# Grouped-query attention: keys projected once per batch as two half-width matmuls, halves moved by DMA

### Which function is being tuned?

```python
# HIDDEN 128, 16 key/value heads of 64, two query heads on each; float32
qkv = inputs @ W_qkv
q = qkv[..., :Q_DIM]...; k = qkv[..., Q_DIM:Q_DIM + KV_DIM]...; v = qkv[..., Q_DIM + KV_DIM:]...
scores = einsum('bhqd,bhkd->bhqk', q, repeat(k, 2)) / sqrt(64) + alibi_bias
attn = softmax(where(causal, scores, -inf), axis=-1)
out = einsum('bhqk,bhkd->bhqd', attn, repeat(v, 2))
return out.transpose(...).reshape(B, S, Q_DIM) @ W_out
```

### Which lines change?

For each batch the two key projections of 512 columns with a 128-wide weight become two matmuls with a 64-wide weight, one into partitions 0 to 63 (first 512 tokens), one into 64 to 127 (second 512), which count as one projection. ScalarE and VectorE write each half by an instruction of its own, and four DMAs per batch copy the missing halves of high and low part across partitions. There are three projections per batch instead of four; in a long chunk the second query projection stands in step 2 (before: step 3), the keys in step 4 directly after the values (before: steps 5 and 6, after the scores).

```diff
-    PROJ_PLAN = {0: {3: 0}, 1: {3: 1, 5: 2, 6: 3}}
+    PROJ_PLAN = {0: {3: 0}, 1: {2: 1, 4: 2}}
@@ sync
+        def twin_keys(g, b):
+            sp.wait_ge(sem("proj_lo"), 6 * g + 3 * b + 3)
+            for keys in (k_hi[b], k_lo[b]):
+                part = keys[:, :].bitcast(F32)
+                sp.dma_start(part[HEAD:P, 0:CH], part[0:HEAD, 0:CH]).then_inc(sem(f"k_twinned{b}"), 16)
+                sp.dma_start(part[0:HEAD, CH:S], part[HEAD:P, CH:S]).then_inc(sem(f"k_twinned{b}"), 16)
...
         with sp.Fori(0, KV_HEADS - 2) as g:
+            twin_keys(g + 1, 0)
             load_v(g + 1, 0)
+            twin_keys(g + 1, 1)
             load_qk(g + 2)
             load_v(g + 1, 1)
             load_wo(g + 1)
@@ ScalarE, proj_hi
             else:
-                A(k_hi[b][:, cs], src, ACT.Copy).then_inc(sem("proj_hi"), 1)
+                A(k_hi[b][0:HEAD, 0:CH], src[0:HEAD, :], ACT.Copy)
+                A(k_hi[b][HEAD:P, CH:S], src[HEAD:P, :], ACT.Copy).then_inc(sem("proj_hi"), 1)
@@ VectorE, proj_lo
             else:
-                V.tensor_tensor(k_lo[b][:, cs], src, k_hi[b][:, cs].bitcast(F32), ALU.subtract).then_inc(sem("proj_lo"), 1)
+                V.tensor_tensor(k_lo[b][0:HEAD, 0:CH], src[0:HEAD, :], k_hi[b][0:HEAD, 0:CH].bitcast(F32), ALU.subtract)
+                V.tensor_tensor(k_lo[b][HEAD:P, CH:S], src[HEAD:P, :], k_hi[b][HEAD:P, CH:S].bitcast(F32), ALU.subtract).then_inc(sem("proj_lo"), 1)
@@ TensorE
         def proj(gg, n, b, dst=bank[7]):
-            i = n % 4
-            MM(dst, wq[:, :] if i < 2 else wk[:, :], ch(H0, 2 * b + i % 2), start=True, stop=True).then_inc(sem("proj_done"), 1)
+            i = n % 3
+            if i < 2:
+                MM(dst, wq[:, :], ch(H0, 2 * b + i), start=True, stop=True).then_inc(sem("proj_done"), 1)
+                return
+            for half in range(2):
+                last = MM(dst[half * HEAD:(half + 1) * HEAD, :], wk[:, :], ch(H0, 2 * b + half), start=True, stop=True)
+            last.then_inc(sem("proj_done"), 1)
...
+        def project(gg, k, n):
+            if n == 0:
+                pe.wait_ge(sem("wqk_loaded"), 32 * gg + 64)
+            pe.wait_ge(sem("proj_lo"), 6 * gg + 6 + n)
+            pe.wait_ge(sem("acc_added"), 1 + 4 * gg + k)
+            proj(gg + 1, n, k // 2)
...
                     if s % 2 == 0 and not (first and k == 0 and s == 0):
                         values_pair(gg, k, s)
+                    n = proj_at(k, s, last)
+                    if n is not None and s == 4:
+                        project(gg, k, n)
                     tiles = tiles_at(gg, k, s, last)
                     if k % 2 and s == 0 and tiles:
-                        pe.wait_ge(sem("proj_lo"), 8 * gg + (8 if k == 1 else 12))
+                        pe.wait_ge(sem("proj_lo"), 6 * gg + (6 if k == 1 else 9))
+                        pe.wait_ge(sem("k_twinned1" if k == 1 else "k_twinned0"), 64 * gg + (64 if k == 1 else 128))
                     for ng, nk, i, T in tiles:
                         scores(ng, nk, i, T)
...
+                    if n is not None and s != 4:
+                        project(gg, k, n)
```

More of the change, by code:

```diff
@@ L83, in program @@
     wq = sb("wq", [P, 2 * HEAD])
-    wk = sb("wk", [P, 2 * HEAD])
+    wk = sb("wk", [P, HEAD])
     wo = sb("wo", [P, P])
@@ L221, in first_tiles @@
         return [T for T in (2 * t - 16, 2 * t - 15) if 0 <= T < FIRST_TILES]
-    PROJ_PLAN = {0: {3: 0}, 1: {3: 1, 5: 2, 6: 3}}
+    PROJ_PLAN = {0: {3: 0}, 1: {2: 1, 4: 2}}
     def proj_at(k, s, last):
         n = PROJ_PLAN[k % 2].get(s)
-        return None if last or n is None else 4 * (k // 2) + n
+        return None if last or n is None else 3 * (k // 2) + n
     def tiles_at(gg, k, s, last):
@@ L321, in _ @@
         sp.dma_start(wq[:, :], w_qkv[:, 0:P]).then_inc(sem("wqk_loaded"), 16)
-        for r in range(2):
-            sp.dma_start(wk[:, r * HEAD:(r + 1) * HEAD], w_qkv[:, KCOL:KCOL + HEAD]).then_inc(sem("wqk_loaded"), 16)
+        sp.dma_start(wk[:, :], w_qkv[:, KCOL:KCOL + HEAD]).then_inc(sem("wqk_loaded"), 16)
         sp.dma_start(wo[:, :], w_out[0:P, :]).then_inc(sem("wo_loaded"), 16)
         sp.dma_start(wv, w_qkv[:, KCOL + KV_HEADS * HEAD:]).then_inc(sem("wv_loaded"), 16)
[L326 to L330, removed]
         def load_qk(g):
-            sp.wait_ge(sem("proj_done"), 8 * g)
+            sp.wait_ge(sem("proj_done"), 6 * g)
             sp.dma_start(wq[:, :], w_qkv[:, bass.ds(g * P, P)]).then_inc(sem("wqk_loaded"), 16)
-            for r in range(2):
-                sp.dma_start(wk[:, r * HEAD:(r + 1) * HEAD], w_qkv[:, bass.ds(g * HEAD + KCOL, HEAD)]).then_inc(sem("wqk_loaded"), 16)
+            sp.dma_start(wk[:, :], w_qkv[:, bass.ds(g * HEAD + KCOL, HEAD)]).then_inc(sem("wqk_loaded"), 16)
+        def twin_keys(g, b):
[4 more added lines that the diff above has]
+                sp.dma_start(part[0:HEAD, CH:S], part[HEAD:P, CH:S]).then_inc(sem(f"k_twinned{b}"), 16)
         def load_v(g, b):
@@ L345, in load_wo @@
             sp.dma_start(wo[:, :], w_out[bass.ds(g * P, P), :]).then_inc(sem("wo_loaded"), 16)
+        twin_keys(0, 0)
+        twin_keys(0, 1)
         load_qk(1)
+        v_view = v_all.rearrange("p t (h d) -> p t h d", d=HEAD)
+        for b in range(B):
+            sp.wait_ge(sem("v_copied_act"), 8 * b + 8)
+            sp.wait_ge(sem("v_copied_dve"), 8 * b + 8)
+            sp.dma_start(v_head[b][:, :, :], v_view[:, 8 * b:8 * b + 8, 0, :]).then_inc(sem(f"v_loaded{b}"), 16)
         with sp.Fori(0, KV_HEADS - 2) as g:
+            twin_keys(g + 1, 0)
             load_v(g + 1, 0)
+            twin_keys(g + 1, 1)
             load_qk(g + 2)
@@ L352, in _ @@
             load_wo(g + 1)
+        twin_keys(KV_HEADS - 1, 0)
         load_v(KV_HEADS - 1, 0)
+        twin_keys(KV_HEADS - 1, 1)
         load_v(KV_HEADS - 1, 1)
@@ L570, in proj_hi @@
         def proj_hi(gg, n, b, src=bank[7]):
-            act.wait_ge(sem("proj_done"), 8 * gg + n + 1)
-            i = n % 4
+            act.wait_ge(sem("proj_done"), 6 * gg + n + 1)
+            i = n % 3
             cs = slice((i % 2) * CH, (i % 2) * CH + CH)
@@ L592, in _ @@
             A(v_all[:, t, 0:CH], bank[4 + (2 * t) % 3], ACT.Copy).then_inc(sem("v_copied_act"), 1)
-            if t < 8:
-                proj_hi(0, t, t // 4, bank[7 if t % 2 else 3])
+            if t < 6:
+                proj_hi(0, t, t // 3, bank[7 if t % 2 else 3])
             if t:
@@ L901, in proj_lo @@
         def proj_lo(gg, n, b, src=bank[7]):
-            dve.wait_ge(sem("proj_hi"), 8 * gg + n + 1)
-            i = n % 4
+            dve.wait_ge(sem("proj_hi"), 6 * gg + n + 1)
+            i = n % 3
             cs = slice((i % 2) * CH, (i % 2) * CH + CH)
@@ L936, in _ @@
             V.tensor_copy(v_all[:, t, CH:2 * CH], bank[4 + (2 * t + 1) % 3]).then_inc(sem("v_copied_dve"), 1)
-            if t < 8:
-                proj_lo(0, t, t // 4, bank[7 if t % 2 else 3])
+            if t < 6:
+                proj_lo(0, t, t // 3, bank[7 if t % 2 else 3])
             for T in first_tiles(t):
@@ L960, in body @@
                     if c == 1 and s == 0 and not last:
-                        proj_lo(gg + 1, 4 * (k // 2), k // 2)
+                        proj_lo(gg + 1, 3 * (k // 2), k // 2)
                     if s == 2 and not (first and k == 0):
@@ L1260, in _ @@
         pe.sem_inc(sem("wout_done"), 1)
-        pe.wait_ge(sem("wqk_loaded"), 48)
+        pe.wait_ge(sem("wqk_loaded"), 32)
         for t in range(NT):
@@ L1277, in _ @@
                     pe.wait_ge(sem("norm_out"), nth(5) + NC)
-                proj(0, t, t // 4, bank[7 if t % 2 else 3])
-            elif t < 10:
-                pe.wait_ge(sem("proj_lo"), t - 1)
+                proj(0, t, t // 3, bank[7 if t % 2 else 3])
+            elif t == 8:
+                pe.wait_ge(sem("proj_lo"), 6)
+                pe.wait_ge(sem("k_twinned0"), 64)
             for T in first_tiles(t):
@@ L1341, in body @@
                             pe.wait_ge(sem("wo_loaded"), 16 * gg + 16)
[L1342 to L1349, removed]
+                        project_out(4 * gg + k - 1, 6 * gg + 6 + (0 if last else (0, 1, 3, 4)[k]))
+                    if n is not None and s != 4:
+                        project(gg, k, n)
         heads(pe, body)
@@ L1353, in _ @@
         values(STEPS * KV_HEADS - 1, 3, 7, 4 * KV_HEADS - 1, 0)
-        project_out(4 * KV_HEADS - 1, 8 * KV_HEADS)
+        project_out(4 * KV_HEADS - 1, 6 * KV_HEADS)
         norm(6)
```

### What did one profiled run look like?

One profiled execution on the slowest core, in us unless ns is written; L12 is line 12 of the kernel. 1 busy time (PEld: TensorE's weight loads), 2 busy tenths in 40 slices (PEclk: granted clock), 3 DMA queues, 4 the chain that ended last, 5 costly groups with the idle time before them and its releaser, 6 DMA issues.

```text
span 1628.7 us, 26190 instructions
## 1 busy us (share of the span) xinstructions
PE 1547.9 (95%) x7190; PEld 883.9 (54%) x7190; DVE 1086.9 (67%) x2444; ACT 988.1 (61%) x2063; POOL 453.2 (28%) x653
## 2 busy tenths in 40 slices
PE   8798899999999999999999999999999989999996
PEld 4344245666666666666666666666666554344442
DVE  5736776777777777777777677777776565564555
ACT  4254566666667666766676666666766454654443
POOL 3400003443334334344344343433443400000000
PEclk9999899999999999999999999999999999999998
DMA  3000000000000000000000000000000200000000
GB/s 101 0 0 1 0 7 11 7 19 12 6 11 18 6 11 6 18 11 6 11 16 8 11 6 18 11 6 11 14 10 8 50 1 0 1 1 0 0 1 26
DMA packets 56073, 18.99 MB, mean 12 GB/s; under 512 B 43896, under 2 KB 55520, under 8 KB 56032
## 3 DMA queue, kind: packets, MB, share of 16 engines
q1 hardware_dynamic: 53392, 17.07, 4.1%
q10 hardware_dynamic: 2640, 1.41, 0.3%
HBM read 9.04 MB, written 1.05 MB: 6 GB/s over the span
## 4 chain that ended last, share of the span: by engine, by line
PE 79%; DVE 9%; ACT 5%; issue 4%; POOL 1%; DMA 0%; DVEq 0%; SPq 0%; ACTq 0%; POOLq 0%
PE bank L1308 16%; PE bank L1295 13%; PE scores_ps L1255 10%; PE scores_ps L1256 8%; PE bank L1244 7%; PE scores_ps L1408 5%; PE bank L1384 3%; PE bank L1408 3%; PE bank L1316 2%; PE bank L1272 2%; ACT AR L584 2%; PE scores_ps L1097 1%; DVE AR L923 1%; PE scores_ps L1205 1%; DVE AR L959 1%
## 5 line engine op out<-in xcount | busy, mean ns | idle before, releaser
L452 POOL TENSOR_SCALAR AR<-AR,rowinv 128x640 f32<-128x640 f32 (+7 forms) x512 | 376.5, 748 | 645.8 <-DVE rowinv L930 645.4
L923 DVE CUSTOM_DVE_ANT_0 AR<-scores_ps,AR 128x640 f32<-128x640 f32 (+7 forms) x512 | 370.4, 755 | 142.7 <-PE scores_ps L1256 134.8
L584 ACT ACTIVATE AR<-AR,negmax 128x640 f32<-128x640 f32 (+7 forms) x512 | 392.1, 769 | 10.0 <-DVE negmax L923 9.1
L1295 PEld LDWEIGHTS bank<-consts,AR 128*128 128x128 f32 x2304 | 264.3, 141 | 153.9 <-issue 96.2
L1295 PE MATMUL bank<-consts,AR 128*128 128x128 f32 x2304 | 326.8, 276 | 12.1 <-DVE AR L959 9.4
L614 ACT ACTIVATE AR<-bank 128x512 f32<-128x512 f32 (+3 forms) x384 | 187.2, 488 | 235.1 <-PE bank L1295 233.6
L1308 PE MATMUL bank<-AR,v_head 128*64 128x512 f32 (+3 forms) x1536 | 290.1, 498 | 0.0
L959 DVE COPY AR<-bank 128x512 f32<-128x512 f32 (+3 forms) x384 | 211.4, 551 | 103.6 <-PE bank L1295 102.6
L1255 PE MATMUL scores_ps<-k_hi,qA 128*128 128x512 f32 (+3 forms) x384 | 154.3, 402 | 7.7 <-DVE negmax L923 7.7
L1308 PEld LDWEIGHTS bank<-AR,v_head 128*64 128x64 f32 x1536 | 93.2, 136 | 114.5 <-issue 95.3
L1255 PE MATMUL scores_ps<-k_hi,qB 128*128 128x512 f32 (+3 forms) x384 | 140.3, 365 | 0.0
(11 more groups left out here) (271 smaller groups left out, 1946.8 us busy)
## 6 DMA issues: line engine op xcount, KB each, us to landing
v_head<-AR SPq DMA_DIRECT2D x32, 256.0 KB, 2.9
AR<-in_L_attn_hidden_states SPq DMA_DIRECT2D x4, 256.0 KB, 4.4
wq<-in_L_attn_W_qkv SPq DMA_DIRECT2D x16, 64.0 KB, 1.8
wk<-in_L_attn_W_qkv SPq DMA_DIRECT2D x32, 32.0 KB, 1.7
wo<-in_L_attn_W_out SPq DMA_DIRECT2D x16, 64.0 KB, 1.7
out<-AR SPq DMA_DIRECT2D x4, 256.0 KB, 2.5
AR<-in_L_wmod SPq DMA_DIRECT2D x2, 384.0 KB, 5.2
AR<-in_L_ffn_expert_w SPq DMA_DIRECT2D x1, 768.0 KB
```

The lines of the kernel that those rows point to most:

```text
L452: g.tensor_scalar(probs[c][j][h], probs[c][j][h], rowinv[:, 8 * c + i:8 * c + i + 1], 1.0, ALU.mult, ALU.mult).then_inc(sem("probs_ready"), 1)
L584: A(probs[c][j][h], biased[i % 2][:, 0:width[c][j]], ACT.Exp, scale=-1.0, bias=negmax[:, 8 * c + i:8 * c + i + 1], accum_out=rowsum[:, 8 * ...
L923: V.tensor_tensor_reduce(out=biased[i % 2][:, 0:n], in0=sp_[:, 0:n], in1=bias_tab[h][:, S - n:S], scale=-HEAD ** -0.5, scalar=3e38, op0=AL ...
L1295: t = nc.tensor.transpose(bank[4 + h][:, j * P:(j + 1) * P], probs[c][j][h][:, s * P:(s + 1) * P], ident)
```

### What were the times without the change?

| | |
|---|---|
| median of 3 runs | 1630.54 us (1627.4 to 1631.42) |
| the profiled execution's own time, and its span | 1630.46 us, 1628.7 us |
| TensorE busy | 1547.9 us (95%) |
| VectorE busy | 1086.9 us (67%) |
| ScalarE busy | 988.1 us (61%) |
| GpSimd busy | 453.2 us (28%) |
| chain that ended last | TensorE 79%, VectorE 9%, ScalarE 5%, issue 4% |
| granted TensorE clock, mean | 0.985 |

### Did it help?

Slower: a run takes 3.8% more time than it did.

The kernel became slower: 1692.68 us median (1690.92 to 1694.19) against 1629.09 us (1627.4 to 1631.42) before in the same series; the ratio is 1.0385, 95% interval 1.0368 to 1.0402. The forecast was 1664 us, 1640 to 1682: the right direction, outside its range.

The account below looks back on a forecast made before the run. TensorE was taken to set the end, 95% busy. Per long chunk +1.3 + 0.7 - 0.85 = +1.15 us, times 30 is +35, less about 2 in the prologue: 1664 us, range 1640 to 1682.

Parts of the forecast that it names:

- first wait: Step 4's second set of transposes waits for VectorE's copy, with the query moved to step 2: about 1.3 us per long chunk.
- second wait: Step 5 to 6: VectorE's copy comes after two reductions and now two key subtractions; taken as 0.7 us per long chunk.
- the saving: Two full-width key projections become one pair, freeing TensorE time that counts in full: about 0.85 us per batch, 25 us in all.
- the prologue: Part before the loop's long chunks: about 2 us taken off the forecast sum there.
- The way to the other side: ScalarE and VectorE order work differently, neither wait appears, 25 us saved remain: 1605 us; faster by over 0.3% given 0.12.

### Why was the prediction wrong?

The main cause of the slower time is the new place of the second query's projection, step 2 instead of step 3 of a long chunk. With this alone, all else as before, the kernel took 1671.9 us, +43; with it alone undone the changed kernel fell from 1692.7 to 1657.2. Most of what remains is the keys' second subtraction in step 4: with one subtraction instead of two it fell further to 1630.8.

The prediction said that TensorE sets the end, so that its new waits, and TensorE time taken away, count in full. For the waits that held: the period of a long chunk grew by 2.15 us, 30 times that is 64.5 us, and 63.6 were measured. For the time taken away it did not.

Its first wait was 1.3 us: the projection in step 2 brings step 3's copy, without which TensorE can't transpose into that bank again, behind ScalarE's halves and VectorE's subtractions. The chain from the projection to the copy's end was forecast at 4.39 us and took 4.40; the loss was 1.40: the 1.3 of waiting, and 0.1 because the second four of the torn block took 0.59 us to the values, where half of the whole block had taken 0.49. This step was right.

Its second wait, 0.7 us at step 6 behind the keys' two subtractions, measured 0.98. The mechanism was right, and its own estimate from the old trace had been 4.8 - 3.8 = 1.0; it took 0.7 without giving a reason. That term is short by 0.28 x 30 = 8 us.

The step that failed is the saving: "about 0.85 us per batch, 25 us in all". It took two projections off and one on, each at its full 0.85. The pair does cost 0.86 behind the values, and the projection of step 5 is worth its full time (left out alone: -27.1 us). But that of step 6 stood between the last scores of an 896-wide tile and the first of the 1024-wide tile that takes the same banks, and VectorE must reduce the first tile in that time (1.09 us, from 0.56 after the start of the tile's last matmul). TensorE needs 1.71 or 1.72 us there in all five of the kernels run that have no projection in that gap; with it, 2.08. So of its 0.86 us only 0.37 can be saved, and 0.10 of this is lost again behind the wait, where the matmuls up to the next transposes take 1.04 us instead of 0.94 (left out alone: -11.3 us by the medians, 0.26 per chunk in the trace). The saving per chunk was 0.86 + 0.27 - 0.86 = 0.27, not 0.85: 0.58 x 30 = 17 us of the miss. The forecast saw no wait in that place of the old trace, and took this as the reason why time freed there counts; the projection was hiding it.

Summed anew: +1.40 + 0.98 - 0.27 = +2.11 per chunk, 63 us; the 0.04 left to the measured 2.15 isn't assigned. The terms' errors, 17 (saving) + 8 (second wait) + 3 (first wait) + 1 (2 us were expected from the prologue, 1.0 came), make up the 29 us of 1692.7 - 1664.

The way to the other side named in the prediction, 1605 us if neither wait appears, was off for the same reason and one more. With query in step 3 and keys in step 5 neither of the two waits appeared, and the time was 1629.6 us, level with before (ratio 1.0009, 0.9998 to 1.002): there the key pair stood between full-width matmuls and cost 1.10 us instead of 0.86, which took what was left of the saving.

The Trainium skill, TensorEngine Tiling (Array Packing), Key Properties, says that different tiles of the array can run matmuls in parallel, and that a change of the tiling mode drains TensorE. The trace agrees with the first (two half-width key matmuls in 0.86 us behind the values, which have the same form); the second would fit the pair's cost of 1.10 us (0.86 + 0.24) between full-width matmuls, though no run here separates the drain from other causes.

DMA is not the cause: in the changed kernel no wait of TensorE in the loop is put down to a DMA, the moves landed in 2.2 to 2.4 us, the kernel that kept all of them, with the query in step 3 and the pair in step 5, took the old time, and the kernel before with only the query moved, without any of them, lost 43 us. Whether the pair pays in step 6, where the gap is, was not tried.

### What carries over to other kernels?

Before crediting the time of work taken off the engine that sets the end, look at what that engine does next and whose result it needs: if another engine's work on a buffer spans the same time, only the part beyond that floor is saved, although the old trace shows no wait there (here 0.27 of 0.86 us). When work is moved earlier on the bound engine, follow what it triggers on the engines behind it, up to the next copy that frees a bank which has no second one to alternate with. And two half-size instructions on 64 partitions can take twice the time of one on 128: count them where a copy stands behind them.

### What did the runs show of the hardware?

A half-width float32 key pair cost 0.86 us behind half-width values (1.05 in the two kernels in which it had to wait there until VectorE had read its bank) and 1.10 us between full-width matmuls; a full-width projection of the same 512 columns took 0.86. A subtraction of 64 x 512 took VectorE 0.66 to 0.69 us, as one of 128 x 512 did (0.67 to 0.69), so splitting by partitions doubles it. 16 MB more of DMA between partitions, in pieces of 128 KB that landed in 2.2 to 2.4 us, left no wait of TensorE in the loop that is put down to them.
